# Interaction network with a tower: the next tile's transposes moved in front of the second layer 0

### Which function is being tuned?

```python
e = jnp.stack([tbl_0[ids[:, 0]], ..., tbl_38[ids[:, 38]]], axis=1)   # 2048 x 39 x 16
def _cin_layer(h, h0, W, b):
    z = jnp.einsum('bhd,bmd->bhmd', h, h0)
    z = z.reshape(z.shape[0], -1, z.shape[-1])
    y = jnp.einsum('oc,bcd->bod', W, z) + b[None, :, None]
    return jax.nn.relu(y)
y0 = _cin_layer(e, e, W0, b0)                                        # 128 outputs
next_hidden, direct0 = (y0[:, :64, :], y0[:, 64:, :])
direct1 = _cin_layer(next_hidden, e, W1, b1)                         # 128 outputs
z = jnp.sum(jnp.concatenate([direct0, direct1], axis=1), axis=-1)
h = jnp.concatenate([z, dense_ctx], axis=1)
h = jnp.maximum(h @ W_top1 + b_top1, 0.0)
h = jnp.maximum(h @ W_top2 + b_top2, 0.0)
y = h @ W_top3
```

### What was edited?

On TensorE the wait for tile i+1's gather and its five transposes move from behind the second layer 0 of tile i to in front of it. On ScalarE the copy of `ps_x` to `x_stage` moves from behind the eviction of that layer 0 to the beginning of the tile. In tile 0 alone the transposes come between the first and the second unit of layer 1, and ScalarE's copy stays where it was. SyncE, GpSimd and VectorE are unchanged.

```diff
-            def layer(acc, steps, rows, weights, orders, done, turn):
+            def layer(acc, steps, rows, weights, orders, done, turn, hook=None):
...
                         splits += 1
+                    if step == 0 and hook is not None:
+                        hook()
...
-            def layer1(i, turn):
-                layer(ps_1, STEPS1, P, (w1_sb, w1_high, w1_low), (PLAIN1, SPLIT1), before(i, turn), turn)
+            def layer1(i, turn, hook=None):
+                layer(ps_1, STEPS1, P, (w1_sb, w1_high, w1_low), (PLAIN1, SPLIT1), before(i, turn), turn, hook)
...
-            def tile(i, next_rows, next_gathered, count):
-
+            def tile(i, next_rows, next_gathered, count, first=False):
+
+                def next_x():
+                    pe.wait_ge(x_staged, i + 1)
+                    pe.wait_ge(next_gathered, count)
+                    transpose_x(next_rows)
+
+                if not first:
+                    next_x()
                 pe.wait_ge(l0_evacuated, i * HALVES + 1)
                 layer0(i, L0_ODD)
-
-                pe.wait_ge(x_staged, i + 1)
-                pe.wait_ge(next_gathered, count)
-                transpose_x(next_rows)
                 pe.wait_ge(l1_evacuated, i * HALVES + 1)
-                layer1(i, L1_EVEN)
+                layer1(i, L1_EVEN, next_x if first else None)
                 pe.wait_ge(l0_evacuated, i * HALVES + 2)
                 layer0(i, L0_EVEN)
                 pe.wait_ge(l1_evacuated, i * HALVES + 2)
                 layer1(i, L1_ODD)
 
-            tile(0, emb[1], gathered[1], 16 * F)
+            tile(0, emb[1], gathered[1], 16 * F, first=True)
...
-            def tile(i):
-
+            def tile(i, first=False):
+
+                if not first:
+                    act.wait_ge(x_written, (i + 1) * (16 * X_WRITES))
+                    stage_x(i + 1)
                 highs0(i, L0_ODD)
                 highs1(i, L1_EVEN, slice(0, AHEAD))
 
...
                 evacuate0(i, L0_ODD)
 
-                act.wait_ge(x_written, (i + 1) * (16 * X_WRITES))
-                stage_x(i + 1)
+                if first:
+                    act.wait_ge(x_written, 16 * X_WRITES)
+                    stage_x(1)
                 highs1(i, L1_EVEN, slice(AHEAD, None))
...
-            tile(0)
+            tile(0, first=True)
```

### What does the profiler show before the change?

One profiled execution on the slowest core, in us unless ns is written; L12 is line 12 of the kernel. 1 busy time (PEld: TensorE's weight loads), 2 busy tenths in 40 slices (PEclk: granted clock), 3 DMA queues, 4 the chain that ended last, 5 costly groups with the idle time before them and its releaser, 6 DMA issues.

```text
span 1583.7 us, 13928 instructions
## 1 busy us (share of the span) xinstructions
PE 1468.9 (93%) x4320; PEld 804.6 (51%) x4320; DVE 1430.1 (90%) x707; ACT 394.1 (25%) x309; POOL 1158.2 (73%) x643
## 2 busy tenths in 40 slices
PE   0069999999999999999999999999999999999999
PEld 0035555555555555555555555555555455555565
DVE  1068999999999999999999999999999999999972
ACT  0012222222222222222212222222212222222244
POOL 7788888888888888888888888888888888100000
PEclk9989999999999999999999999999999999999999
DMA  2588758676787758776787868676777768666300
GB/s 66 112 213 211 174 152 194 164 182 160 200 190 180 190 148 193 171 171 162 198 191 183 186 158 194 162 179 165 186 190 180 190 144 191 161 165 169 80 0 1
DMA packets 112522, 257.54 MB, mean 163 GB/s; under 512 B 19691, under 2 KB 54224, under 8 KB 112485
## 3 DMA queue, kind: packets, MB, share of 16 engines
q1 hardware_dynamic: 92054, 251.84, 63.6%
q0 software_dynamic: 20448, 5.45, 3.7%
HBM read 236.50 MB, written 20.72 MB: 162 GB/s over the span
## 4 chain that ended last, share of the span: by engine, by line
DVE 27%; PE 26%; DMA 20%; issue 15%; SPq 8%; POOL 2%; ACT 1%; DVEq 0%; ACTq 0%; POOLq 0%
DVE unit_ring L701 23%; PE ps L418 17%; DMA x_tiles<-x_rows 11%; DMA x_rows<-x_stage 6%; PE ps L429 5%; SPq L334 3%; SPq L320 3%; DMA y_rows<-l_out 2%; POOL emb L387 2%; SPq L350 2%; DVE low_ring L741 2%; DVE l_out L780 2%; ACT l_out L583 1%; PE ps L492 1%; PE ps L493 0%
## 5 line engine op out<-in xcount | busy, mean ns | idle before, releaser
L387 POOL DMA_INDIRECT emb<-in_tbl,ids_ring x624 | 1148.9, 1841 | 190.2 <-issue 190.2
L418 PE MATMUL ps<-unit_ring,w_sb 128*128 128x512 f32 (+1 forms) x2304 | 1029.5, 598 | 46.5 <-DVE unit_ring L701 43.3
L701 DVE TENSOR_TENSOR unit_ring<-s_tiles,t_tiles 128x2048 f32<-128x2048 f32 x320 | 717.1, 2285 | 12.8 <-PE ps L418 7.8
L418 PEld LDWEIGHTS ps<-unit_ring,w_sb 128*128 128x128 f32 (+1 forms) x2304 | 432.5, 191 | 558.1 <-issue 490.6
L570 ACT ACTIVATE high_ring<-unit_ring 128x2048 fp32r<-128x2048 f32 (+1 forms) x160 | 279.0, 1744 | 869.3 <-DVE unit_ring L701 869.1
L741 DVE TENSOR_TENSOR low_ring<-unit_ring,high_ring 128x2048 fp32r<-128x2048 f32 (+1 forms) x160 | 331.4, 2071 | 2.5 <-ACT high_ring L570 2.5
L701 DVE TENSOR_TENSOR unit_ring<-x_tiles 117x2048 f32<-117x2048 f32 (+1 forms) x128 | 252.9, 2020 | 87.4 <-DMA x_tiles<-x_rows 87.1
L429 PE MATMUL ps<-high_ring,w_high 128*128 128x512 f32 (+1 forms) x576 | 243.2, 503 | 0.0
L429 PE MATMUL ps<-high_ring,w_low 128*128 128x512 f32 (+1 forms) x576 | 179.3, 393 | 0.0
L429 PE MATMUL ps<-low_ring,w_high 128*128 128x512 f32 (+1 forms) x576 | 177.9, 390 | 0.0
L429 PEld LDWEIGHTS ps<-high_ring,w_high 128*128 128x128 f32 (+1 forms) x576 | 109.1, 189 | 86.8 <-issue 76.4
(11 more groups left out here) (40 smaller groups left out, 184.8 us busy)
## 6 DMA issues: line engine op xcount, KB each, us to landing
s_tiles<-x_rows SPq DMA_DIRECT2D x160, 512.0 KB, 16.1
x_tiles<-x_rows SPq DMA_DIRECT2D x160, 468.0 KB
t_tiles<-y_rows SPq DMA_DIRECT2D x128, 512.0 KB, 7.7
emb<-in_tbl,ids_ring POOLq DMA_INDIRECT x624, 7.1
x_rows<-x_stage SPq DMA_DIRECT2D x32, 256.0 KB, 7.9
y_rows<-l_out SPq DMA_DIRECT2D x32, 256.0 KB, 3.0
x_rows<-x_stage SPq DMA_DIRECT2D x16, 128.0 KB, 7.1
x_rows<-x_stage SPq DMA_DIRECT2D x32, 56.0 KB, 7.6
```

Of the source, the lines that this page charges most:

```text
L387: nc.gpsimd.indirect_dma_start(out=emb[i % EMBS][:, f * D:(f + 1) * D], out_offset=None, in_=tables[f], in_offset=bass.IndirectOffsetOnAxi ...
L418: mm = nc.tensor.matmul(acc[:, cols], weights[:, order.index(pair), :], unit_ring[0:rows, slot, n, cols], start=(first and n == 0), stop=( ...
L701: nc.vector.tensor_tensor(out[:, 0:len(unit), :], operand(left, [a for a, _ in unit]), operand(right, [b for _, b in unit]), ALU.mult).the ...
```

### How fast was the old version?

| | before |
|---|---|
| time, median of 3 runs | 1583.62 us (1583.28 to 1584.4) |
| profiled execution: time, span | 1585.52 us, 1583.7 us |
| TensorE matmul busy | 1468.9 us (93%) |
| VectorE busy | 1430.1 us (90%) |
| ScalarE busy | 394.1 us (25%) |
| GpSimd busy | 1158.2 us (73%) |
| VectorE, forming units (L701) | 717.1 + 252.9 us |
| TensorE, five transposes a tile (L410) | 12.5 us in all |
| chain that ended last, by engine | DVE 27%, PE 26%, DMA 20%, issue 15%, SPq 8% |

### Did it help?

New time over old: 1.0091, so slower.

The change made the kernel slower: 1599.02 us (median of 5 runs, 1593.92 to 1606.5) against 1583.62 us, a ratio of 1.0091 with a 95% interval of 1.0066 to 1.0116. That is 15.4 us by the medians and 14.4 us by the ratio. The five executions of the change lie 12.6 us apart; 22 executions of the kernel before, taken beside the experiments, lay 13.6 us apart, so a single execution says little here.

The account below looks back on a forecast made before the run. TensorE and VectorE were taken as both nearly full, with the transfers in one DMA queue closing the ring. The sum was 1583.6 + 7.7 (steady tiles) - 2 (start) = 1589 us, range 1580 to 1597.

Parts of the forecast that it names:

- the steady tiles: Tiles after the start: five transposes ahead of layer 0's end delay it 0.55 us each, 7.7 us over 14 tiles.
- the term for the start: Kernel's first tiles: one layer 1 unit moved ahead, less waiting at tile 2's transposes; counted as minus 2 us net.
- the first gather's wait: TensorE's 9.55 us wait at the start, now with 3 to 4 us of layer 1 work ahead of it.
- the lead: TensorE's 3 to 4 us gained at the start, said to be given back at tile 2 with 1 to 2 us waiting.
- The landing: Arrival of tile 2's last gather, issued just before 194.73 and expected about 7 us later, near 202.
- the slots of the ring: VectorE's product buffers freed by TensorE in layer 0: the first free ones come 0.55 us later.
- the loads of x: End of the one-queue chain of y write, t loads and x write: 0.55 us later, with few tiles having slack.

### Why was the prediction wrong?

The direction was right and the size was not: +5.4 us was forecast, with 1597 us as the upper bound, and the time rose by 15.4 us to 1599.02 us (14.4 us by the ratio of 1.0091). A tile here is 128 rows, tiles are counted from 0, and x stands for a tile's transposed embeddings, which go through DRAM before VectorE multiplies them.

**The slowdown has two causes, and the forecast had only one of them.** With five gathers of tile 2 left out, so that TensorE no longer waited for that tile's gather, the ratio to the kernel before fell from 1.0091 to 1.0045. So the wait is worth 7.3 us (an estimate of 2 to 12 us with the two intervals). The rest is the steady tiles: they cost about 10.4 us, where 7.7 us had been forecast. Against both stands a gain of 3.3 us ahead of the wait. The steady tiles are the larger cost, and they were foreseen; what put the time outside the range is the wait.

**The wait for a gather.** The transposes of tile 2 need its 39 gathers. In their old place TensorE came to them at 211.95 us, 10 us after the last had landed (201.3 us by the trace). In front of layer 0 it came at 196.6 us and waited 6.69 us, until 203.28 us. With five gathers fewer the wait was gone, and the eviction of the layer 0 behind it ended at 210.0 us instead of 219.5 us.

**The failed step is the term for the start.** The forecast counted minus 2 us net: 3 to 4 us of TensorE's work moved ahead of the first gather's wait, and 1 to 2 us of waiting at tile 2. The eviction in question came 6.2 us later than before (219.5 against 213.3). These 6.2 us add up in the trace: TensorE began the layer 0 at 204.37 instead of 200.27 us, and its plain matmuls took 12.55 instead of 10.46 us. Three things were wrong in that term.
- It booked the lead twice. The text said that the lead is given back at tile 2, and then kept it in the sum. A wait that ends at a fixed time (the gather) turns all of the lead into waiting: 3.7 of the 6.69 us are the lead itself. By its own numbers the term was plus 1 to 2 us.
- The landing moved. Near 202 us was right for the kernel before; in the change TensorE had the gather at 203.28 us.
- The wait has an aftermath that wasn't priced. The granted clock stood at 0.50 from 203 to 206 us and at 0.57 from 206 to 209 us, the transposes took 1.30 instead of 0.71 us, and the 24 plain matmul records of layer 0 took 2.1 us more. The Trainium skill says on the page "TensorE: Matmul & The Clock Gate", section "Part 1: The HAM clock gate", that TensorE's clock is 1.2 GHz when it is idle and 2.4 GHz when it is busy. The windows agree: 0.50 behind the idle stretch in the change, 1.00 in the same stretch where no gather was waited for.

The lead was real: without the wait the eviction ended 3.3 us earlier than before, where 3 to 4 us had been forecast.

**The steady tiles lose what was forecast, and in most runs more.** The forecast was 0.55 us a tile, 7.7 us over 14 tiles, since the five transposes now delay the end of layer 0. With the wait for the gather taken away, the kernel was still 7.1 us slower than before (ratio 1.0045) although its start was 3.3 us ahead, so the steady tiles cost about 10.4 us, 0.7 us each. With only the tiles from tile 2 on in the new order, the 13 behind the first took 89.60 us each against 89.21, 0.4 us more. In the profiled execution of the change, its slowest, it was 90.27 against 89.21 us.

**Where the 0.55 us comes out.** The forecast named two places, the slots of the ring in which VectorE puts its products and the loads of x. In every steady tile of the change VectorE waits about 0.67 us for TensorE to free a slot. A tile of the change in which VectorE waited for nothing else took 88.59 us, and one without any wait took 88.04 us before: the difference is the 0.55 us of the five transposes. On top come the waits for x (counted from 215 us on), and the two parts together give the mean tile in the profiles: before, 88.04 us and 15.8 us of waits for x over 14 tiles make 89.2; in the change 88.59 and 23.2 us make 90.3, with ScalarE's copy put back 88.59 and 18.4 us make 89.9, and with the new order from tile 2 on 88.59 and 12.3 us over 13 tiles make 89.5. So the 0.55 us is there in every tile, and the waits for x, which came out both shorter and longer than before, are what makes the steady loss differ from run to run.

The path through x carries the delay as well, once the ring doesn't. With the transposes put behind the second unit of layer 0, the ring waits went back to the old level and the tile without a wait took 88.07 us, but the waits for x rose to 28.8 us and the mean tile took 89.90 us. So cutting the ring wait alone gave little. With the x write sent ahead of the y write, the waits for x vanished from tile 1 on, the ring wait stayed, and the undisturbed tile took 88.6 us.

**What was right.** The staged x was ready 18 us ahead of its write's issue (839.2 and 857.32 us), because SyncE's queue was unchanged. Only with that queue changed as well did the early transposes bring anything: 1589.67 us, ratio 1.0023. That is still not below the kernel before. TensorE ran into the gathers four more times, which brought the mean tile back to 89.23 us, and the wait for tile 2's gather was still there.

**ScalarE's move is innocent.** With its copy alone back in the old place the kernel took 1597.75 us (ratio 1.0078, an interval that overlaps the change's), and VectorE's 6.3 us wait for ScalarE's rounding became a 9.2 us wait for a ring slot.

What stays open: how long the waits for x are in an average execution, since they differ from tile to tile and from run to run (none to 3.3 us a tile in the change). TensorE's wait for tile 2's gather ended between 201.1 and 207.7 us in the five profiled kernels that have it. That this moving landing is what spreads their times wasn't shown.

### What carries over to other kernels?

A consumer that is moved ahead in program order meets its producer earlier: before moving it, subtract the landing time of what it needs from its new start, with every gain upstream already taken off, because a wait that ends at a fixed time swallows all of that gain. Add to such a wait on TensorE the stretch at the lower clock behind it. And an operation as small as 0.55 us, put in front of work that feeds both a ring of buffers and a chain of transfers, is paid once in every turn of the loop, while the data that it makes early gain nothing as long as the queue behind it serves them in the old order.

### What did the runs show of the hardware?

GpSimd's gathers go at VectorE's pace. While VectorE multiplied, one took 1.9 us or more (1.3 us right behind the load of the ids), and while it waited, 0.94 us. The timeline of GpSimd in the kernel before, where VectorE does a reduction from 118.56 to 120.64 us and is idle from 122.96 to 128.50 us:

```profile
119.64 0.94 POOL L387 DMA_INDIRECT emb<-in_tbl,ids_ring  x1 [0.30 <-issue]
120.89 2.88 POOL L387 DMA_INDIRECT emb<-in_tbl,ids_ring  x1 [0.30 <-issue]
124.08 0.94 POOL L387 DMA_INDIRECT emb<-in_tbl,ids_ring  x1 [0.30 <-issue]
125.33 0.94 POOL L387 DMA_INDIRECT emb<-in_tbl,ids_ring  x1 [0.30 <-issue]
```

The Trainium skill says on the page "SBUF — State Buffer", section "Who interferes with whom", that a VectorE instruction with two SBUF inputs contends with a GpSimd instruction that reads SBUF; these rows agree, and so does the 0.94 us of the gather at 119.64 us beside VectorE's reduction, which has one input. It has a consequence here: while VectorE waits less, fewer of the fast gathers fit in. With the waits for x gone, GpSimd took 90.8 us for a tile's gathers in most tiles. In the change VectorE no longer idles from 122.96 to 128.50 us, the gathers of that stretch took 1.9 us or more, and those of tile 2 were all issued by 197.5 us instead of 194.7 us. That the one caused all of the other wasn't isolated: that time varied between the runs.
